# A three-layer graph network with the edge weights of layer one kept in DRAM for layers two and three

**Profiler page.** How to read it: one execution, slowest core, us unless ns; L and a number is a source line. 1 busy time by engine, 2 the same in 40 slices (tenths; PEclk the granted TensorE clock), 3 DMA queues, 4 the chain that set the end, 5 groups by cost and what they waited for, 6 DMA issues and landing times. The chain is left out here.

```text
span 2995.3 us, 59606 instructions
## 1 busy us (share of the span) xinstructions
PE 2609.2 (87%) x18388; PEld 2407.6 (80%) x18388; DVE 2126.9 (71%) x5989; ACT 1279.9 (43%) x2735; POOL 2227.6 (74%) x2363
## 2 busy tenths in 40 slices
PE   7999999999999788888888888878888888888887
PEld 6888888988889677778777787767877888777786
DVE  6777777777778566666666666656767777776776
ACT  6767766777666322233323333323223233333232
POOL 7777777777777677777777777767777777777775
PEclk9999999999999899999999999988899999999999
DMA  6565555665566445555555555545555555555553
GB/s 170 156 159 156 160 160 157 162 160 158 159 159 161 139 142 146 143 147 146 146 146 146 146 146 147 145 133 146 151 148 153 153 149 158 149 157 150 157 151 113
DMA packets 317060, 451.39 MB, mean 151 GB/s; under 512 B 156128, under 2 KB 203719, under 8 KB 316743
## 3 DMA queue, kind: packets, MB, share of 16 engines
q0 software_dynamic: 112608, 307.65, 37.2%
q1 hardware_dynamic: 203604, 139.69, 16.5%
q10 hardware_dynamic: 530, 0.18, 0.0%
HBM read 402.46 MB, written 44.82 MB: 149 GB/s over the span
## 5 line engine op out<-in xcount | busy, mean ns | idle before, releaser
L624 POOL DMA_INDIRECT xg<-x,idx x1564 | 1482.2, 948 | 504.6 <-issue 346.6
L694 ACT ACTIVATE xg<-xg 128x512 f32<-128x512 f32 x1173 | 739.4, 630 | 1663.3 <-DVE xg L1092 1662.0
L790 PE MATMUL bank<-S,xg 128*128 128x96 f32 x9384 | 1329.4, 287 | 127.5 <-DVE acc L948 93.2
L1092 DVE TENSOR_TENSOR xg<-xg,bank 128x512 f32<-128x512 f32 x1173 | 804.7, 686 | 779.8 <-issue 340.4
L790 PEld LDWEIGHTS bank<-S,xg 128*128 128x128 f32 x9384 | 1192.7, 199 | 199.5 <-ACT xg L694 173.2
L771 PE MATMUL bank<-wsb,at 128*128 128x256 f32 x4692 | 917.4, 319 | 186.1 <-DVE xg L1092 153.5
L624 POOL DMA_INDIRECT xg<-in_x_dram,idx x782 | 743.1, 950 | 243.3 <-issue 166.7
L771 PEld LDWEIGHTS bank<-wsb,at 128*128 128x128 f32 x4692 | 689.8, 198 | 266.3 <-issue 113.0
L948 DVE TENSOR_TENSOR acc<-acc,bank 128x192 f32 x2346 | 812.7, 346 | 40.7 <-PE bank L790 22.6
L842 PE MATMUL bank<-W,acc 128*128 128x256 f32 (+1 forms) x1764 | 498.8, 406 | 3.0 <-DVE acc L948 3.0
L842 PEld LDWEIGHTS bank<-W,acc 128*128 128x128 f32 (+1 forms) x1764 | 381.5, 256 | 6.0 <-DVE acc L948 3.5
(11 more groups left out here) (64 smaller groups left out, 687.9 us busy)
## 6 DMA issues: line engine op xcount, KB each, us to landing
at<-attr_t SPq DMA_DIRECT2D x390, 128.0 KB
xg<-x,idx POOLq DMA_INDIRECT x1564
attr_t<-at SPq DMA_DIRECT2D x195, 128.0 KB
xg<-in_x_dram,idx POOLq DMA_INDIRECT x782
hs<-in_edge_attr_dram SPq DMA_DIRECT2D x194, 64.0 KB
x<-t SPq DMA_DIRECT2D x96, 128.0 KB
xblk<-x SPq DMA_DIRECT2D x96, 128.0 KB
xblk<-in_x_dram SPq DMA_DIRECT2D x48, 128.0 KB
```

The costliest lines, as they stand in the source:

```text
L624: eng.indirect_dma_start(out=xg[:, n % XR, :], out_offset=None, in_=xs[l], in_offset=bass.IndirectOffsetOnAxis(ap=idx[:, tile(j):tile(j) + ...
L694: eng.activation(v, v, ACT.Relu).then_inc(s_r, 1)
L790: last = eng.matmul(pA[V % 2][:, 192 * i + 96 * h:192 * i + 96 * h + 96], xg[:, n % XR, 128 * h:128 * h + 128], S[:, slot(l, 2 * q + i), : ...
L1092: eng.tensor_tensor(v, v, pE[Q % 2][:, :].rearrange("p (i d) -> p i d", i=2), ALU.mult).then_inc(s_m, 1)
```

**Old kernel.**

| what | value |
|---|---|
| time, median of 3 runs | 2992.47 us (2992.41 to 2993.18) |
| the profiled execution: its own time | 2996.99 us |
| the profiled execution: its span | 2995.3 us |
| TensorE busy (matmuls) | 2609.2 us, 87% |
| TensorE weight loads | 2407.6 us, 80% |
| VectorE busy | 2126.9 us, 71% |
| ScalarE busy | 1279.9 us, 43% |
| GpSimd busy | 2227.6 us, 74% |
| granted TensorE clock, mean | 0.957 |
| DMA moved | 451.39 MB, mean 151 GB/s |

**Computes.**

```python
ew = edge_attr @ edge_w + edge_b                      # (100000, 32) @ (32, 256)
rel_masks = [(edge_type == i) for i in range(3)]
inv_cnt = [1.0 / maximum(segment_sum(m, dst), 1.0) for m in rel_masks]
for l in range(3):
    residual = x
    msg = relu(x[src] * ew)
    out = 0
    for i in range(3):
        h = segment_sum(msg * rel_masks[i][:, None], dst) * inv_cnt[i][:, None]
        out = out + h @ weights[l, i]
    out = out + x @ roots[l] + biases[l]
    x = residual + relu(out)
x = layernorm(x_in + x)
```

**Change tried.**

- In layer one, ScalarE copies each pair's edge weights from PSUM to one of four places in blocks of `acc` that are not in use at that time. VectorE reads the weights from there, and SyncE stores them to DRAM (`kept`, 256 KB for each pair). The turned attributes are stored no more.
- In layers two and three, TensorE computes no edge weights. SyncE loads the kept ones, four pairs ahead, into the buffers that held the attributes and `wsb`, and VectorE multiplies by them.
- The two banks `pE` so freed join `pA`: the sums of pairs go around four banks there, and VectorE adds them three pairs after the product and no longer two. The selectors have a ring of 16 tiles there (8 before).
- Gathered rows have seven pair buffers in layers two and three (six before); `oh_a` and `hb` move into a shared tile `spare` for it. Each pair of gathers has one semaphore, and only its first gather waits for the buffer.
- Other steps of layers two and three (turning of x, zeroing, block operations, stores, root, norm) move by one to three pairs. In the last pair of each layer, the two tiles' sums go to two banks, and VectorE takes its operations in an order of their own.

The diff, cut to its core:

```diff
@@ sizes and buffers
+    XL, EL = 7, 4
...
-    attr_t = nc.dram_tensor("attr_t", (NG, 64, 512), F32).ap()
+    kept = nc.dram_tensor("kept", (NP, 128, 2 * D), F32).ap()
...
+        spare = sb("spare", [128, 64 * AR + NT // 2])
...
+        S_more = hs[:, :, :, :].rearrange("p a b c -> p (a b c)").rearrange("p (s w) -> p s w", w=WK)
...
@@ helpers
+        def turn_step(l, k):
+            return starts[k] - (7 if k == NB - 1 else 4 if l else 2)
+        def copy_step(l, k):
+            return turn_step(l, k) + (3 if l else 1)
+        def lag(l):
+            return 3 if l else 2
+        def place_of(l, q):
+            n = (l - 1) * NP + q
+            return n, n % XL, n // XL + 1
+        def rows_of(l, q):
+            if l == 0:
+                return xg[:, 2 * q % XR:2 * q % XR + 2, :]
+            _, i, _ = place_of(l, q)
+            return (xg[:, 2 * i:2 * i + 2, :] if i < XR // 2
...
+        def scratch(q):
+            c = 384 * (blocks[q % EL] if q >= 60 else 24 + q % EL)
+            return acc[:, :, c:c + D]
+        def kept_at(l, q):
+            i = ((l - 1) * NP + q) % EL
+            return (at[:, i, :] if i < TR else wsb[:, :, :].rearrange("p a d -> p (a d)")).bitcast(F32)
...
         def mix_step(l, k, m):
             if m == 0 and k == NB - 1:
-                return NP - 2
+                return NP - 1
             return starts[k] + (2 * m if wide(l, k) else 1 + m)
...
+        def sums_bank(l, q, i):
+            V = l * NP + q
+            if l == 0:
+                return pA[(V + (i if q == NP - 1 else 0)) % 2]
+            return (pA[0], pA[1], pE[0], pE[1])[(q + (i if q == NP - 1 else 0)) % 4]
...
+        def selector(l, j, w=1):
+            if l == 0:
+                return S[:, slot(j):slot(j) + w, :]
+            g = ((l - 1) * NQ + j // 4) % 4
+            i = 4 * (g % 2) + j % 4
+            return (S if g < 2 else S_more)[:, i:i + w, :]
...
@@ SyncE
-            def keep_attr(g):
-                w = 128 * tiles_of(g)
-                eng.wait_ge(s_atc, g + 1)
-                eng.dma_start(attr_t[g, :, 0:w], at[0:64, g % TR, 0:w].bitcast(F32)).then_inc(s_ao[g % TR], 16)
-            def reload_attr(l, g):
-                G = l * NG + g
-                eng.wait_ge(s_e, l * NP + 2 * max(0, g - TR + 1))
-                w = 128 * tiles_of(g)
-                eng.dma_start(at[0:64, G % TR, 0:w].bitcast(F32), attr_t[g, :, 0:w]).then_inc(s_at[G % TR], 16)
+            def keep(q):
+                eng.wait_ge(s_ec, q + 1)
+                eng.dma_start(kept[q].rearrange("p (i d) -> p i d", i=2), scratch(q)).then_inc(s_ko[q % EL], 16)
+            def load_kept(l, q):
+                n, i = (l - 1) * NP + q, ((l - 1) * NP + q) % EL
+                if n >= EL:
+                    eng.wait_ge(s_m, NP + n - EL + 1)
+                eng.dma_start(kept_at(l, q), kept[q]).then_inc(s_kl[i], 16)
...
-                    late = (13, 9, 15)[l]
+                    late = (13, 11, 17)[l]
+                    if l == 1:
+                        eng.wait_ge(s_e, NP)
+                        for i in range(EL):
+                            eng.wait_ge(s_ko[i], 16 * uses(1, i, EL, NP))
                     for q in range(-4, end):
                         if l == 0 and q % 2 == 0:
                             if 3 <= q // 2 + 4 < NG:
                                 load_attr(q // 2 + 4)
-                            if 0 <= q // 2 < NG:
-                                keep_attr(q // 2)
-                        if l and q % 2 == 0 and q // 2 + 2 < NG:
-                            reload_attr(l, q // 2 + 2)
+                        if l == 0 and 0 <= q < NP:
+                            keep(q)
+                        if l and q + EL < NP:
+                            load_kept(l, q + EL)
...
@@ GpSimd
-            def gather(l, j):
-                n = l * NT + j
-                if n >= XR:
-                    eng.wait_ge(s_sc, 2 * ((n - XR) // 2 + 1))
+            def gather(l, q, i):
+                if l == 0:
+                    done = s_g[q % (XR // 2)]
+                    if q >= XR // 2 and i == 0:
+                        eng.wait_ge(s_sc, 2 * (q - XR // 2 + 1))
+                else:
+                    done = s_gl[place_of(l, q)[1]]
+                    if i == 0:
+                        eng.wait_ge(s_sc, l * NT + 2 * max(0, q - XL + 1))
+                c = tile(2 * q + i)
                 eng.indirect_dma_start(
-                    out=xg[:, n % XR, :], out_offset=None, in_=xs[l],
-                    in_offset=bass.IndirectOffsetOnAxis(ap=idx[:, tile(j):tile(j) + 1], axis=0)).then_inc(s_g[n % XR], 16)
+                    out=rows_of(l, q)[:, i, :], out_offset=None, in_=xs[l],
+                    in_offset=bass.IndirectOffsetOnAxis(ap=idx[:, c:c + 1], axis=0)).then_inc(done, 16)
...
@@ ScalarE
+            def weights_out(q):
+                eng.wait_ge(s_e, q + 1)
+                if q >= EL:
+                    eng.wait_ge(s_m, q - EL + 1)
+                    eng.wait_ge(s_ko[q % EL], 16 * (q // EL))
+                if q == 60:
+                    eng.wait_ge(s_d1, EL)
+                eng.activation(scratch(q), pE[q % 2].rearrange("p (i d) -> p i d", i=2), ACT.Copy).then_inc(s_ec, 1)
...
-                            v = xg[:, (2 * Q) % XR:(2 * Q) % XR + 2, :]
-                            eng.activation(v, v, ACT.Relu).then_inc(s_r, 1)
+                            eng.activation(rows_of(l, q), rows_of(l, q), ACT.Relu).then_inc(s_r, 1)
+                        if l == 0 and 0 <= q + 1 < NP:
+                            weights_out(q + 1)
...
+                            if 24 <= clear_step[q] < 24 + EL:
+                                eng.wait_ge(s_m, 60)
+                                eng.wait_ge(s_ko[clear_step[q] - 24], 16 * 15)
                             clear(*columns(clear_step[q]))
                         if l < L - 1:
-                            for k in starting(q, 5 if l else 7):
-                                eng.wait_ge(s_d1, NB * l + k + 1)
-                                a, b = columns(blocks[k])
-                                eng.activation(acc[:, :, a:b], zcol[:, 0:1].unsqueeze(2)
-                                               .to_broadcast([128, 2, b - a]), ACT.Copy).then_inc(s_z, 1)
+                            for k in starting(q, 8 if l else 7):
+                                if l or k >= EL:
+                                    eng.wait_ge(s_d1, NB * l + k + 1)
+                                    zero(l, k)
...
+                            if l == 0 and q == NP:
+                                eng.wait_ge(s_m, NP)
+                                for k in range(EL):
+                                    eng.wait_ge(s_ko[k], 16 * uses(1, k, EL, NP))
+                                    zero(l, k)
...
@@ TensorE
-            def edge_weights(l, q):
-                Q = l * NP + q
+            def edge_weights(q):
                 g = q // 2
-                sl, times = ring(l, g, TR, NG)
                 if q % 2 == 0:
-                    if l == 0:
-                        eng.wait_ge(s_atc, g + 1)
-                    else:
-                        eng.wait_ge(s_at[sl], 16 * (times - uses(1, sl, TR, NG)))
-                if Q >= 2:
-                    eng.wait_ge(s_m, Q - 1)
+                    eng.wait_ge(s_atc, g + 1)
+                if q >= 2:
+                    eng.wait_ge(s_ec, q - 1)
+                for i in range(2):
+                    c = 256 * (q % 2) + 128 * i
+                    for p in range(2):
+                        last = eng.matmul(pE[q % 2][:, 256 * i:256 * i + 256], at[:, g % TR, c:c + 128],
+                                          wsb[:, p, :], start=(p == 0), stop=(p == 1))
+                last.then_inc(s_e, 1)
+            def collect(l, q):
+                V = l * NP + q
+                eng.wait_ge(s_r, V + 1)
                 if l and q == 0:
                     eng.wait_ge(s_f0, NB * l)
                     eng.wait_ge(s_f1, NB * l)
-                for i in range(2):
-                    c = 256 * (q % 2) + 128 * i
-                    for p in range(2):
-                        last = eng.matmul(pE[Q % 2][:, 256 * i:256 * i + 256], at[:, sl, c:c + 128],
-                                          wsb[:, p, :], start=(p == 0), stop=(p == 1))
-                last.then_inc(s_e, 1)
-            def collect(l, q):
-                V = l * NP + q
-                eng.wait_ge(s_r, V + 1)
-                if V >= 2:
+                if l and q < 4:
+                    eng.wait_ge(s_acc, l * NT)
+                elif l:
+                    eng.wait_ge(s_acc, 2 * (V - 3))
+                elif V >= 2:
...
+                    if q == NP - 1 and i == 1:
+                        eng.wait_ge(s_acc, 2 * (V - 2) if l else 2 * V)
                     for h in range(2):
-                        last = eng.matmul(pA[V % 2][:, 192 * i + 96 * h:192 * i + 96 * h + 96],
```

(182 more changed lines are left out.)

16 lines of the change are left out of this document (4 added, 12 removed).

**Estimate beforehand.** The prediction took GpSimd's chain of gathers, 1.25 us apart, to bound the kernel. TensorE's saving counted 0 and the layers' ends -1.5 us: 2992.5 - 1.5 = 2991 us, range 2985 to 3012.

**Outcome.** The edit cost 4.6% of the run time.

The changed kernel takes 3132.23 us in the median of 8 runs (3124.95 to 3137.79), the kernel before, run beside it, 2992.82 us (2990.94 to 2996.12). The ratio is 1.0463 (95% interval 1.0450 to 1.0475): 139 us slower, far outside the forecast range of 2985 to 3012.

A forecast was written before the change was run, and what follows sets the result against it.

The forecast's parts named there:

- What bounds the kernel: All three layers: GpSimd sets the pace, gathers starting 1.25 us apart; 2346 of them make 2932 of 2995 us.
- A lower granted clock: Layers' ends: a lower TensorE clock there would cost a few us each; no chance of its own given.
- As many gathers as before at the same price: Layers two and three: taking 0.78 us a pair off TensorE gains 0, since GpSimd's gathers keep number and price.
- The ends of the layers: Last pair of each layer: first half added without waiting for the second, 0.5 us at each of three ends, -1.5 us.
- ScalarE and DMA fit: ScalarE in layer one needs 2.34 to 2.40 of 2.5 us a pair; DMA share about 0.89, layer two 0.79.
- The strongest rival that was named: Layer one: copy between product and relu makes ScalarE need 2.6 us a pair, +39 us, 3030 us; slower overall 0.24.

**Why the prediction was wrong.**

**The cause.** The changed kernel is 139 us slower because VectorE's multiply of gathered rows by edge weights reads both inputs from SBUF, where it read one from PSUM, and holds up the gathers that GpSimd starts meanwhile. GpSimd's chain of gathers sets the time, so each hold goes straight into it: the 2346 gathers took 2352.6 us in place of 2225.3, which is 127.3 us more, and the profiled span grew by 126.8. With the second input put back into PSUM and all of the new stores, loads and copies left in, the kernel took 3002.3 us against 3000.4 for the kernel before on that chip (ratio 1.0007, 0.9998 to 1.0017). With nothing but the second input moved to SBUF in the kernel before, it took 3075.5 us against the same 3000.4.

**What bounds the kernel: right.** The prediction said that GpSimd sets the pace with one gather in 1.25 us, and that TensorE's product of edge weights is off the path. In the kernel that keeps the rest of the change but reads the second input from PSUM, TensorE is rid of that product in two layers, and the time is as before within 0.2%. A lower granted clock in these layers (0.78 in place of 0.97 in the same stretch) cost nothing either.

**"As many gathers as before at the same price": the step that failed.** The number held, the price didn't: 1.003 us for one, not 0.949. The prediction took the 0.95 us as fixed, as it read the same in layers one and two of the kernel before. It gave the multiply's new input no price and didn't ask where its operands lie; the multiply's own duration hardly changed (693 ns against 687 in layer two). The trace of before had the sign in it. Of the 2334 gathers after the first 25 us, 33 were over 1.0 us, and each of them started while VectorE ran one of its few operations that read two SBUF tensors. One of these is the residual, with `t` and `xblk` as its inputs. In the timeline of the kernel before, a gather that starts 0.06 us into it takes 1.18 us:

```profile
1591.49 0.41 DVE L1002 SCALAR_TENSOR_TENSOR t<-t,xblk 128x256 f32<-128x256 f32 x1
1591.55 1.18 POOL L624 DMA_INDIRECT xg<-x,idx  x1 [0.30 <-PE bank L790]
```

In the same trace, the 381 gathers that started 0.1 to 0.5 us into a multiply from PSUM took 0.95 us each. The size follows from the trace of the changed kernel. There a held gather ends about 1.50 us after the multiply's start, so one that starts x us into it loses 0.55 - x. With one multiply for each 2.5 us, and gathers that start at random in it, my estimate is that a gather loses 0.55/2.5 x 0.275 = 0.06 us in the mean, 142 us for 2346. The gathers of the profiled execution lost 127 us.

The Trainium skill has the rule, on the page "SBUF — State Buffer", section "Who interferes with whom": a VectorE instruction with two SBUF inputs contends with a GpSimd instruction that reads SBUF, since its second input comes through the read interface that the two share. This case agrees: 469 gathers of the changed kernel were over 1.0 us, and beside each ran a VectorE instruction of that kind, the multiply for 425 of them and a residual or the split of the attributes into a high and a low part for 44. With the second input in PSUM the multiply held none of 529 that started 0.1 to 0.5 us into it. That the gather reads SBUF for its list of row numbers is the likely reason, and is argued, not shown. The same section says that a `tensor_tensor` was not seen to stall a DMA that GpSimd issues, and infers that writing descriptors needs the write interface. For this indirect gather the measurement is another, 1.40 us in place of 0.95 for a start 0.1 us into the multiply, and it decides.

**The ends of the layers: small, as forecast, in another split.** The prediction had 0.5 us less at the end of each of the three layers, -1.5 us in all. From the last gather's end to the end of the run it went from 18.5 to 14.2 us, the two gaps between layers from 28.8 us together to 28.6, and the first waits of GpSimd on TensorE in layer one from 5.2 us to 9.1. In sum that is 0.6 us less.

**ScalarE and DMA fit, as forecast.** ScalarE's copy took 584 ns, and ScalarE was busy 170 us of 200 in layer one; with the second input back in PSUM, and so without the holds, 178.5 us. The prediction feared that ScalarE, with its waits, would need 2.6 us for a pair there. It didn't: with the input in PSUM the stretch from 400 to 600 us had 160 gathers, and 161 before the change. The DMA share was 0.79 to 0.82 in layer one and 0.74 in layer two, where the prediction had 0.89 and 0.79. The traffic's only price was indirect. With it cut to a sixteenth and the second input still in SBUF, the kernel took 3058.5 us, 58 us over the kernel before in place of the changed kernel's 139: the multiplies then mostly fell right behind the start of a gather (486 of 703 at 0.2 to 0.4 us after it, against 180 of 715), where they hold nobody. The rows land sooner and more evenly then: a multiply starts 1.79 to 2.37 us after its pair's second gather instruction in 80% of the pairs, against 2.11 to 3.53 us in the changed kernel. With the input in PSUM the whole traffic cost less than 0.2%. So the traffic costs nothing by itself, but it raised the number of gathers that a multiply held.

**The strongest rival that was named was the wrong one.** It was a late ScalarE in layer one, 3030 us. With layer one alone multiplying from PSUM, the copy still in place, the kernel took 3081.2 us, 81 us over the kernel before in place of 139, and layer one's gathers were at 0.951 us. Layer one's last gather ended at 993.6 us, against 1041.8 in the changed kernel and 990.0 before. So nearly all of layer one's share of the loss was the holds too, and not the copy.

**What to carry to other kernels.**

Where GpSimd's DMA issues set the time, look at what VectorE reads: moving one operand of a frequent two-input operation from PSUM to SBUF can cost more than the traffic that goes with it, though neither instruction's own price shows it in the kernel before. Check the price of the pacing instruction by the phase of its neighbours (start inside, start outside), and look at the few long ones in the old trace: here they named the kind of instruction that hurt when it became frequent. Work taken from an engine that doesn't set the pace brought nothing, here 0.78 us of TensorE time for each pair in two layers.

**What the runs showed of the hardware.**

- In the changed kernel, held is the gather that starts second. One that starts before the multiply keeps its 0.95 us, and a multiply that starts 0.05 us or more into a gather takes 0.69 us in the median (0.70 at most). Only when the two start almost together does the multiply lengthen and the gather keep its 0.95 us: the multiply took 0.70 to 0.72 us when it started within 0.02 us behind a gather (19 times), and 0.72 to 0.77 us when it started within 0.04 us ahead of one (42 times of 44).
- The hold shrinks one for one with the time that the multiply has left: 1.405, 1.306, 1.204, 1.111 us for a start 0.1, 0.2, 0.3, 0.4 us into it.
- The granted TensorE clock, 0.97 of 2.4 GHz in layer two of the kernel before (1300 to 1500 us), was 0.78 there with the edge weight product gone, between the levels of 2.4 and 1.2 GHz in the mean. Over the whole run, the products of the gathered rows with the selectors took 316 and 337 ns in the mean (the two selector tiles) instead of 287. It cost no time here, since GpSimd sets the pace.
- A gather by GpSimd cost 0.95 us and a gap of 0.30 whether 146 or 238 GB/s were moving.
